# A macaron block (MoE FFN, attention, MoE FFN) on 8 cores: router weights, masks, routing and gates take other places in the static order

**Trace summary.** How to read it: one execution, slowest core, us unless ns; L and a number is a source line. 1 busy time by engine, 2 the same in 40 slices (tenths; PEclk the granted TensorE clock), 3 DMA queues, 4 the chain that set the end, 5 groups by cost and what they waited for, 6 DMA issues and landing times. The chain is left out here.

```text
span 348.3 us, 5056 instructions; the slowest of 8 cores (338.9 to 348.3 us)
## 1 busy us (share of the span) xinstructions
PE 315.3 (91%) x1622; PEld 245.2 (70%) x1622; DVE 240.4 (69%) x590; ACT 204.1 (59%) x401; POOL 158.6 (46%) x141
## 2 busy tenths in 40 slices
PE   6496879899999998789999999989999979899696
PEld 4385667587877875466776677657766669898695
DVE  3359669968978886897987886506566246885464
ACT  1244525345466432689858967899879824664152
POOL 2095708530211114714548866788656604650021
PEclk9569989999999999999999999999999978999699
DMA  5945620342200700102000300000000709102300
GB/s 124 265 124 159 179 93 26 97 132 60 53 11 32 151 0 6 55 3 46 18 0 0 63 1 0 2 2 0 2 1 4 119 32 279 56 2 45 94 0 15
DMA packets 18041, 20.48 MB, mean 59 GB/s; under 512 B 2208, under 2 KB 13664, under 8 KB 17760
## 3 DMA queue, kind: packets, MB, share of 16 engines
q1 hardware_dynamic: 16880, 19.73, 22.0%
q10 hardware_dynamic: 1136, 0.44, 0.5%
HBM read 17.71 MB, written 0.33 MB: 52 GB/s over the span
## 5 line engine op out<-in xcount | busy, mean ns | idle before, releaser
L513 ACT ACTIVATE h_hi_f<-ps_hf 128x512 fp32r<-128x512 f32 (+1 forms) x128 | 62.4, 491 | 85.0 <-PE ps_hf L898 84.9
L445 POOL TENSOR_TENSOR probs_lo<-probs,probs_hi 128x512 fp32r<-128x512 f32 x69 | 88.5, 1296 | 51.0 <-ACT probs_hi L525 29.1
L776 DVE SCALAR_TENSOR_TENSOR h_lo_f<-ps_hf,h_hi_f 128x512 fp32r<-128x512 f32 (+1 forms) x128 | 69.7, 552 | 28.0 <-ACT h_hi_f L513 27.2
L524 ACT ACTIVATE probs<-ps_s 128x512 f32<-128x512 f32 x64 | 38.6, 603 | 19.4 <-PE ps_s L1054 11.7
L525 ACT ACTIVATE probs_hi<-ps_s 128x512 fp32r<-128x512 f32 x64 | 38.5, 601 | 0.0
L893 PE MATMUL ps_hf<-xT_hi,w_hi 128*128 128x512 f32 (+1 forms) x64 | 25.3, 395 | 12.5 <-ACT xT_hi L461 4.7
L731 DVE CUSTOM_DVE_ANT_0 ps_i<-ps_i,mask_q 128x512 f32<-128x512 f32 x48 | 33.0, 715 | 4.3 <-PE ps_i L962 4.0
L1050 PE MATMUL ps_s<-q_both,k_twice 128*128 128x512 f32 x80 | 32.2, 403 | 1.2 <-ACT probs_hi L525 1.2
L1072 PE MATMUL ps_v<-probs_hi,v_hi 128*66 128x512 f32 x80 | 33.2, 415 | 0.0
L858 POOL TENSOR_TENSOR acc_f<-acc_f,shared 128x512 f32<-128x512 f32 x10 | 13.2, 1321 | 41.5 <-DVE shared L794 41.5
L1076 PE MATMUL ps_v<-probs_lo,v_hi 128*66 128x512 f32 x80 | 31.6, 394 | 0.2 <-POOL probs_lo L445 0.2
(11 more groups left out here) (263 smaller groups left out, 761.6 us busy)
## 6 DMA issues: line engine op xcount, KB each, us to landing
gate_all<-gate_rows SPq DMA_DIRECT2D x12, 512.0 KB, 6.0
raw<-in_w SPq DMA_DIRECT2D x23, 256.0 KB, 5.7
w_last_f<-in_w_last SPq DMA_DIRECT2D x11, 256.0 KB, 6.1
q_max<-q_both SPq DMA_DIRECT2D x4, 512.0 KB, 5.7
raw<-in_wq SPq DMA_DIRECT2D x1, 512.0 KB, 4.8
shared<-in_wo SPq DMA_DIRECT2D x1, 512.0 KB, 4.1
x_rows<-in_x SPq DMA_DIRECT2D x1, 256.0 KB, 6.4
raw<-in_wk SPq DMA_DIRECT2D x1, 256.0 KB, 4.5
```

What stands on the lines that cost most here:

```text
L445: ops.tensor_tensor(now.probs_lo[:, n % ATT_LAG, :], now.probs[:, n % ATT_LAG, :], now.probs_hi[:, n % ATT_RING, :].bitcast(F32), ALU.subt ...
L513: nc.scalar.activation(now.h_hi[:, ring(m), 0:width], now.ps_h[m % H_BANKS][:, 0:width], ACT.Relu).then_inc(relu_done, 1)
L524: nc.scalar.activation(now.probs[:, n % ATT_LAG, :], now.ps_s[n % 2][:], ACT.Exp, bias=bias, scale=SCALE)
L776: nc.vector.scalar_tensor_tensor(out=now.h_lo[:, ring(m), 0:width], in0=now.ps_h[m % H_BANKS][:, 0:width], scalar=0.0, in1=now.h_hi[:, rin ...
```

**Old kernel.**

- time, median of 3 runs: 347.68 us (347.58 to 349.03)
- profiled execution: its own time: 350.05 us
- span of its slowest core (core 1): 348.3 us
- spans of the 8 cores: 338.9 to 348.3 us
- mean granted TensorE clock, cores: 0.955 (core 1) to 0.970
- busy in the span: PE / DVE / ACT / POOL: 315.3 / 240.4 / 204.1 / 158.6 us
- PE busy in 0 to 20 us, granted clock: 12.44 us, 0.74
- PE busy in 20 to 30 us, granted clock: 8.70 us, 0.83
- PE busy in 270 to 290 us, granted clock: 18.24 us, 0.83
- PE busy in 310 to 330 us, granted clock: 16.50 us, 0.85

**Computes.**

```python
def ffn(x):                       # x: rows after layer norm, 128 features
    probs = softmax(x @ Wr)       # 8 experts
    top_v, top_i = top_k(probs, 2)
    gates = top_v / sum(top_v)
    cw = sum(gates[:, :, None] * one_hot(top_i, 8), axis=1)
    out = 0
    for e in range(8):            # every expert on every row
        h = relu(x @ W1[e] + b1[e])          # 128 -> 512
        out = out + cw[:, e:e+1] * (h @ W2[e] + b2[e])
    return out

x = hidden_states                           # (4, 1024, 128) float32
x = x + 0.5 * ffn(layernorm(x))
x = x + attention(layernorm(x))             # 16 heads of 64, 4 KV heads, causal
x = x + 0.5 * ffn(layernorm(x))
```

**Patch.** The router weights are split after the first hidden tiles rather than ahead of the read-out of the transposes, the b2 load gets a semaphore of its own, and the logits come after hidden tile 2. The first three routing stages of chunk 0 stand ahead of the steps and the others follow more densely; the second norm starts a step earlier. GpSimd's masks and ones are built at the start of chunk 1, and ScalarE's addition to the mask follows at step 10 of it. The load of the rest of W1's last row for expert 0 moves from ScalarE's queue to SP's, and SP waits for the first slices of W1 before it issues more. In the second layer the transposes of chunk 3 come one step earlier, its logits and routing three. Chunk 3 uses its first gates seven steps later. The gates of chunks 2 and 3 are loaded in four pieces of two experts, not two of four.

```diff
--- before.py
+++ after.py
@@ -46,7 +46,7 @@
 ROUTE_STEPS = 14
 NORM_TILES = (TPC, TPC, TPC, TPC, CHUNKS[2], CHUNKS[3])
 WARM_UP, WARM_KEEP = 12, 2
-LATE_GATES = (7, 0, 0, 0)
+LATE_GATES = (7, 0, 0, 7)
 Y_BANKS = 3
 GATE_SLOTS = 4
 STEPS = [(i, g, kt) for i in range(SLOTS_Q) for g in range(KV_HEADS) for kt in range(2 * i + 2)]
@@ -136,20 +136,21 @@
         self.do("lower", 0)
         self.do("hidden", 1)
         self.do("lower", 1)
+        self.do("hidden", 2)
         self.item("logits", 0)
-        self.do("hidden", 2)
         self.do("lower", 2)
+        self.route(0, range(3))
         self.do("weights", 1)
         at = {}
 
         def put(n, *what):
             at.setdefault(n, []).append(what)
 
-        for s in range(14):
-            put(s // 2, "route", 0, s)
+        for n, s in zip((0, 1, 1, 2, 2, 3, 3, 4, 4, 5, 5), range(3, 14)):
+            put(n, "route", 0, s)
         for n, e in zip((3, 6, 10, 14, 17, 20), range(2, EXPERTS)):
             put(n, "weights", e)
-        for s, what in zip((7, 8, 8, 9, 11), self.norm(1)):
+        for s, what in zip((6, 7, 7, 7, 9), self.norm(1)):
             put(s, *what)
         put(12, "item", "xT", 1)
         put(15, "item", "logits", 1)
@@ -250,10 +251,10 @@
             put(s, *what)
         for k, n in enumerate((5, 8, 15, 19)):
             put(n, "weights", EXPERTS + k)
-        put(17, "item", "xT", 5)
-        put(21, "item", "logits", 3)
+        put(16, "item", "xT", 5)
+        put(18, "item", "logits", 3)
         for s in range(14):
-            put(22 + s * 9 // 14, "route", 3, s)
+            put(19 + s * 9 // 14, "route", 3, s)
         self.chunk(2, at, following=True)
         at.clear()
         put(5, "item", "sumT", 2)
@@ -358,7 +359,7 @@
         now.w2_raw = raw[:, RAW * FF:].rearrange("p (r f) -> p r f", r=RAW)
 
         first_in = [sem(f"first_in{t}") for t in range(TPC)]
-        rows_in_sem, small_in, warm_set = sem("rows_in"), sem("small_in"), sem("warm_set")
+        rows_in_sem, small_in, b2_in_sem, warm_set = sem("rows_in"), sem("small_in"), sem("b2_in"), sem("warm_set")
         other_in_sem, wo_in_sem, own_in = sem("other_in"), sem("wo_in"), sem("own_in")
         w1_first_in = sem("w1_first_in")
         w1_in_sem, w2_in_sem = ([sem(f"{w}_in{j}") for j in range(2 * EXPERTS - KEPT)] for w in ("w1", "w2"))
@@ -367,7 +368,7 @@
         w1_reduced, first_reduced, first_upper, first_lower = (sem(n) for n in ("w1_reduced", "first_reduced", "first_upper",
                                                                                 "first_lower"))
         gates_out = sem("gates_out")
-        gate_in = [[sem(f"gate_in{c}_{k}") for k in range(4 if c < HALVES else 2)] for c in range(2 * HALVES)]
+        gate_in = [[sem(f"gate_in{c}_{k}") for k in range(4)] for c in range(2 * HALVES)]
         w1_upper, w2_upper, w1_lower, w2_lower = sem("w1_upper"), sem("w2_upper"), sem("w1_lower"), sem("w2_lower")
         own_upper, own_lower = sem("own_upper"), sem("own_lower")
         stats_ready, mean_ready, var_ready = sem("stats_ready"), sem("mean_ready"), sem("var_ready")
@@ -780,6 +781,8 @@
         def dve_gated(dve, c, e):
             E, width = EXPERTS * c + e, CHUNKS[c] * P
 
+            if E == 0:
+                dve.wait_ge(b2_in_sem, 16)
             dve.wait_ge(h_used, FSL * (E + 1))
             dve.wait_ge(*gate_landed(c, e))
             if e >= 2:
@@ -1102,8 +1105,7 @@
             e = expert(j)
             cols = REST if j == 0 else slice(0, FF)
             sp.dma_start(now.w1_raw[:, j % RAW, cols], w1_in[e, :, cols]).then_inc(w1_in_sem[j], 16)
-            if j > 0:
-                load_last(sp, j)
+            load_last(sp, j)
             sp.dma_start(now.w2_raw[:, j % RAW, :].rearrange("p (f d) -> p f d", f=FSL),
                          w2_in[e].rearrange("(f p) d -> p f d", p=P)).then_inc(w2_in_sem[j], 16)
 
@@ -1173,6 +1175,7 @@
                     for t in range(0, TPC, 2):
                         sp.dma_start(halves[0][:, t, :], rows_in[0, :, t, :]).then_inc(first_in[t], 16)
                     sp.dma_start(now.w1_raw[:, 0, FIRST], w1_in[0, :, FIRST]).then_inc(w1_first_in, 16)
+                    sp.wait_ge(w1_first_in, 32)
                     for j in range(EXPERTS):
                         if j >= RAW:
 
@@ -1213,7 +1216,8 @@
 
                     nc.gpsimd.affine_select(out=earlier[:], in_=earlier[:], compare_op=ALU.is_ge, fill=1.0, base=0,
                                             pattern=[[-1, EXPERTS], [1, EXPERTS]], channel_multiplier=0).then_inc(consts, 1)
-                    pool_follow(pool, plan.blocks[0][:plan.blocks[0].index(("hidden", 0))])
+                    filling = plan.blocks[0].index(("own_weights",))
+                    pool_follow(pool, plan.blocks[0][:filling])
 
                     nc.gpsimd.memset(ident_b[:], 0.0).then_inc(consts, 1)
                     nc.gpsimd.memset(mask_q[:], 0.0).then_inc(consts, 1)
@@ -1230,29 +1234,28 @@
                                             pattern=[[0, QPK], [1, P]], channel_multiplier=-1).then_inc(consts, 1)
                     pool.wait_ge(consts, 11)
                     set_ones(pool, 0)
-                    pool_follow(pool, plan.blocks[0][plan.blocks[0].index(("hidden", 0)):])
+                    pool_follow(pool, plan.blocks[0][filling:])
 
                 @block.scalar
                 def _(act):
                     order = plan.blocks[0]
-                    start = order.index(("weights", 0)) + 1
+                    start, masking = order.index(("hidden", 1)) + 1, order.index(("second", HSTEPS + 9))
                     for t in range(1, TPC, 2):
                         act.dma_start(halves[0][:, t, :], rows_in[0, :, t, :]).then_inc(first_in[t], 16)
                     act.dma_start(now.w1_last[:, 0, FIRST], w1_last_in[0, :, FIRST]).then_inc(w1_first_in, 16)
-                    load_last(act, 0)
                     act.dma_start(wr_raw[:], wr_in).then_inc(small_in, 16)
                     act.dma_start(wr_last[:], wr_last_in.partition_broadcast(P)).then_inc(small_in, 16)
-                    act.dma_start(b2[:], b2_in).then_inc(small_in, 16)
+                    act.dma_start(b2[:], b2_in).then_inc(b2_in_sem, 16)
                     act_follow(act, order[:start])
                     act.wait_ge(wr_reduced, 1)
                     nc.scalar.activation(wr_parts[:, 0:EXPERTS], wr_less[:], ACT.Copy).then_inc(wr_upper, 1)
-                    act_follow(act, order[start:order.index(("own_weights",))])
+                    act_follow(act, order[start:masking])
 
                     act.wait_ge(other_in_sem, 16)
                     act.wait_ge(consts, 11)
                     nc.scalar.activation(mask_q[:, SEQ - P:], mask_q[:, SEQ - P:], ACT.Identity,
                                          bias=other[:, 0:1]).then_inc(masked, 1)
-                    act_follow(act, order[order.index(("own_weights",)):])
+                    act_follow(act, order[masking:])
 
                     act.wait_ge(max_in, 16)
 
@@ -1261,18 +1264,18 @@
                     order = plan.blocks[0]
                     nc.vector.memset(xT_lo[:, 1, :].bitcast(F32), 0.0).then_inc(warm_set, 1)
                     nc.vector.memset(xn[:, :, P - 1:], 1.0)
-                    start, ready = order.index(("hidden", 0)), order.index(("weights", 0)) + 1
+                    ready, start, masking = (order.index(x) for x in (("lower", 0), ("lower", 1), ("second", HSTEPS + 9)))
                     dve_follow(dve, order[:ready])
-                    dve.wait_ge(small_in, 48)
+                    dve.wait_ge(small_in, 32)
                     nc.vector.tensor_tensor(wr_less[:], wr_raw[:], wr_last[:], ALU.subtract).then_inc(wr_reduced, 1)
                     dve_follow(dve, order[ready:start])
                     dve.wait_ge(wr_upper, 1)
                     nc.vector.tensor_tensor(wr_parts[:, EXPERTS:], wr_less[:], wr_parts[:, 0:EXPERTS].bitcast(F32),
                                             ALU.subtract).then_inc(wr_lower, 1)
                     dve.wait_ge(consts, 5)
-                    for some in (order[start:order.index(("own_weights",))], order[order.index(("own_weights",)):]):
-                        dve_follow(dve, some)
-                        dve.wait_ge(masked, 1)
+                    dve_follow(dve, order[start:masking])
+                    dve.wait_ge(masked, 1)
+                    dve_follow(dve, order[masking:])
 
                 @block.tensor
                 def _(pe):
@@ -1311,7 +1314,7 @@
                     for i in range(2, SLOTS_Q):
                         copy_queries(sp, i)
                     store_gates(sp, 2)
-                    for k in range(2):
+                    for k in range(4):
                         load_gates(sp, 2, k)
 
                 @block.gpsimd
```

**Forecast.** TensorE was taken to bound most of the span (busy 315.3 of 348.3 us); start 3, masks 2.5 and end 5.8 sum to 11.3 us, less 1.3 gives 10 us, to 337.7 us, range 331.5 to 343.5.

**Outcome.** Change in run time: -2.4%.

The kernel takes 340.19 us (median of 4 runs, 339.02 to 341.56) beside 347.84 us before (347.58 to 349.03, runs on the same chip): the ratio is 0.976, with an interval of 0.973 to 0.980. That is 7.65 us less, where 10 us were forecast; the time lies in the forecast range of 331.5 to 343.5 us.

What follows compares the result with a forecast made beforehand.

Steps and rivals of the forecast that it cites:

- the start gives 3 us: Start of the kernel: first transposes' read-out freed from router split and b2 load, 3 us gain after a possibly later second tile.
- GpSimd's masks cost 2.5 us: First layer: masks and ones built ahead of expert 1's lower weights, PE later waiting for expert 2's; moving them gains 2.5 us.
- the end 5.8 us: Last chunk: later use of gates and earlier routing remove PE's 3.4 us wait and 2.4 us of slow matmuls, together 5.8 us.
- 2.4 us of half clock: Last chunk, behind the gates' wait: about 28 matmuls at 0.21 us, each 0.09 us too much, 2.4 us to save.
- 1.3 us off its sum: Whole kernel: deduction of 1.3 us because the rows are the slowest core's and other cores' stalls or clocks are milder.
- the crowding of VectorE in chunk 2: Third chunk: crowding of VectorE replaces the end's stall; named only in the slower case, with no size of its own.
- its sentence on the other side: Slower case: load queue's wait delays expert weights some 4 us, half clock lasts longer, VectorE crowded; about 349 us, chance 0.03.

**Why the time was forecast nearly right, and for half of it from the wrong cause.**

The main cause of the gain is that work which PE needs no longer stands behind VectorE's products that wait for gates, in two places. In chunk 0 the second norm now comes ahead of the first gated product: with the norm alone put back, attention started 4.0 us later and the kernel took 344.99 us, a ratio of 0.988 (0.981 to 0.995) to the kernel before, where the change has 0.976 (0.973 to 0.980). In chunk 3 the first gated products come seven steps later: the stretch from the transposes at step 5 to the end went from 27.1 to 22.4 us in the mean of the cores, with the second layer's part of the change alone as well.

**The forecast said that the start gives 3 us, as the read-out of the first transposes no longer stands behind the router's split and the b2 load. This step failed.** The first hidden matmul did come earlier, by 4.5 us, even more than that. But with split, loads and masks all as before, and the first matmul at 13.2 us again, attention started at 129.0 us beside 128.2: the lead is worth 0.8 us, no more than kernels with the same first layer differ (127.8 to 128.8 us). PE ran into the next waits instead. On the core where this was worst a single wait of 5.6 us for the read-out had turned into 3.7 us for the router's lower part, 1.7 for weights and 0.9 for the lower part of x; in the mean of the cores, beside the same kernel with split and loads as before, a first matmul 4.5 us earlier left PE only 1.1 us less idle time by the end of chunk 0. The forecast took a wait off the path without asking what would be ready at the new time.

**It said that GpSimd's masks cost 2.5 us, by way of expert 2's weights. This step failed too.** With masks and ones built early again, 5.3 us of GpSimd's time, attention started at 127.1 us and the kernel took 339.78 us (0.978, 0.976 to 0.981). PE did then wait longer ahead of expert 2, 1.25 to 3.3 us beside 0.25 to 2.8 with the change, but it was no later for it at attention.

**It left out the second norm.** This was the largest missing term, put at nothing, and the trace of the kernel before had it in plain view. VectorE's and PE's rows on its core 1:

```profile
43.80 0.75 DVE L794 SCALAR_TENSOR_TENSOR shared<-ps_yf,b,gate_all 128x512 f32<-128x512 f32 x1 [2.54 <-DMA gate_all<-gate_rows]
44.46 0.68 DVE L776 SCALAR_TENSOR_TENSOR h_lo_f<-ps_hf,h_hi_f 128x512 fp32r<-128x512 f32 x1
45.06 1.10 DVE L608 TENSOR_SCALAR xn<-x_rows,moments,rstd 128x127 f32<-128x127 f32 x4
45.54 1.00 PE L910 MATMUL ps_if<-ident,xn 128*128 128x128 f32 x4 [3.46 <-DVE xn L608]
```

The gated product waits for the gates, the norm's last stage stands two operations behind it, and PE stands behind that: 3.46 us here, 1.8 to 3.5 us in all cores, and none at that place after the change. Not all of it is the wait for gates: where they were in time, with the norm put back, PE still waited 1.8 us. The diff moves this stage from step 11 to step 9, ahead of the gated product at step 10. The rest of the 7.2 us, about 2.4 after the norm's 4.0 and the 0.8 of split, loads and masks, is left to the earlier logits and routing of chunk 0: VectorE finished the routing at 35.2 us before, 30.7 us with split, loads and masks put back, and the gates landed at 42.9 and 39.3 us in the mean. That share was not tested by itself, and shares taken by putting things back need not add up.

**It gave the clock of the first layer no term.** It had noted a granted clock of 0.74 over the first 20 us, but its terms for the start and the masks were waits alone. Of the 7.2 us up to attention only 4.5 are idle time of PE (16.9 and 12.4 us in the mean of the cores); the other 2.7 us are the same matmuls at a higher clock, as TensorE spent 17.5 us at the level of 1.2 GHz before and 8.1 after. In the first 30 us that is 12.8 us and 7.3, and from there to attention 4.7 and 0.8. The second part hangs on the norm, and with it put back it is 5.2 us again: close to the end of PE's wait at the second transposes, between 39 and 48 us, the clock fell for 3.4 to 6.8 us in six of eight cores before, in seven with the norm put back, and in one with the change. For the first 30 us no experiment shows which edit brought it.

**It gave the end 5.8 us, a wait of 3.4 us and 2.4 us of half clock. The mechanism held; the size was that of one core.** On the core that the rows came from, the last stretch went from 28.5 to 22.4 us, 6.1 us; in the mean of the cores it is 4.7 us, 3.0 of idle time and 1.7 of clock, since their waits were between 1.6 and 4.6 us and not all of them saw the clock fall. In every core the stretch is now 22.4 us. The delay of the gated products and the loading in four pieces were not tried apart. The forecast had taken 1.3 us off its sum for this spread, nearly the difference.

**It put the crowding of VectorE in chunk 2 only into its sentence on the other side. It belonged in the sum:** that stretch became 2.3 us longer. With only the last chunk's routing put back to its old steps the stretch was 38.4 us (38.2 before, 40.5 with the change), the last stretch 22.4 us all the same, and the kernel took 338.46 us. So the earlier routing brought nothing, since the seven steps of delay had already covered the load of the gates, and it cost about 2 us. The interval of this run, 0.970 to 0.980, does not separate it from the change; the traces do, by a wait of 1.36 us and one of 0.36 us that are in the change and not in it.

That the time came near is in good part luck: 5.5 us were forecast at the start from two causes that gave about 0.8 together, and 7.2 us came from others. In the mean of the cores the whole is 7.2 less 2.3 plus 4.7, 9.5 us between the mean spans, near the 10 us of the forecast; the slowest core's time moved by 7.65. Either part alone was too small or too uncertain for more: with the first layer's part alone the ratio was 0.982 (0.975 to 0.990), with the second layer's alone 0.992 (0.988 to 0.996).

**What to carry to other kernels.**

In a static order, look first for operations that wait for a transfer, and ask what stands behind them on the same engine that doesn't need it: moving a norm ahead of such an operation was worth 4.0 us, 2.8 of idle time and the rest mostly a clock that had fallen behind the wait, where a first matmul 4.5 us earlier was worth 0.8. Before a wait is put into a sum, follow the engine to its next wait and see whether that is ready earlier too; a lead at the start of a chain of loads and weight splits was gone by the end of the chunk. And where a consumer has been moved late enough, moving its producer early as well only adds work in a crowded place.

**What the hardware showed.**

**VectorE held up by GpSimd.** In chunk 2 the sum of the logits has 16 elements in each partition. In the change it started 0.05 us behind a subtraction of GpSimd (294.32 us, for 1.28 us), took 1.27 us and ended with it; it was so on all eight cores. In its old place it took 0.31 us, and there it ended with an addition of GpSimd (295.89 us, for 0.74 us; the sum 296.35 us). In chunk 0 of the change this sum, with 32 elements there, took 0.18 us when GpSimd was idle, and up to 1.20 us behind one of its subtractions. With the masks built early it took 0.18 us in the middle of a memset of GpSimd (15.61 us; the memset 15.24 us, for 0.94 us). The Trainium skill, in "SBUF — State Buffer", section "SBUF: two separate sides", says that VectorE, when it reads two operands from SBUF, and a GpSimd operation that reads SBUF take a shared pair of ports as a lock for the whole instruction, and that the later one is blocked and not slowed. The trace agrees: the sum reads two SBUF operands and lasted until GpSimd's subtraction had ended, while the memset, which reads nothing, did not hold it up. VectorE's lowering of hidden tiles has one operand in PSUM, and stayed at 0.39 to 0.43 us in chunk 2 whatever GpSimd did.

**Small loads behind large ones.** The b2 load is 4 KB. It landed 9.7 us after its issue in the kernel before (3.62 to 13.35 us on the slowest core, 11.2 to 13.35 us on all) and 4.1 us after it in the change (3.12 to 7.24 us, 7.0 to 7.9 us on all), where SP asks for no large weights until the first slices have landed, though the small loads are issued by ScalarE and the large ones by SP, but for one of ScalarE's own that stood ahead of the small ones before. The Trainium skill, in "DMA: Bandwidth & Descriptors", section "Issuing engines are not separate DMA queues", says that transfers run on the same 16 DMA engines whichever engine starts them; these two landings agree with that. Without SP's wait, but with ScalarE's large load still gone from ahead of the small ones, b2 landed at 9.5 to 10.4 us, so both edits have a part in it.

**The clock behind attention.** At the passage from attention to the second layer TensorE's clock fell to the level of 1.2 GHz for 6.8 us in some cores and not in others: two of eight before, two of eight after, five of eight with the norm put back, and one to six of eight over all the kernels here. The idle time at the passage was 1.4 us in cores of both kinds. Where it fell, the stretch from attention's end took 42.1 us in the change, and 39.2 to 41.1 us elsewhere. What decides it was not tested.
